# FSMN and ternary layer on one core: first 1/std, W1 rounding, tap sums, projection order and filter constant rearranged

**Profile.** How to read it: one execution, slowest core, us unless ns; L and a number is a source line. 1 busy time by engine, 2 the same in 40 slices (tenths; PEclk the granted TensorE clock), 3 DMA queues, 4 the chain that set the end, 5 groups by cost and what they waited for, 6 DMA issues and landing times.

```text
span 105.4 us, 3273 instructions
## 1 busy us (share of the span) xinstructions
PE 100.0 (95%) x1304; PEld 92.1 (87%) x1304; DVE 85.8 (81%) x182; ACT 66.4 (63%) x140; POOL 61.4 (58%) x104
## 2 busy tenths in 40 slices
PE   6987999999999999999999999999999999999990
PEld 6965699886989898888989899999999999999980
DVE  0679999899999989746953409999999999999961
ACT  5176179458988988887802513444899599999000
POOL 7928637659897979498754040000265439999500
PEclk9999999999999999999999999999999999999999
DMA  2999801388959929980000000000000002657996
GB/s 58 289 354 202 220 28 31 101 299 257 244 72 148 158 43 180 153 167 23 0 0 6 0 6 6 0 6 6 0 6 6 0 0 78 221 199 242 311 340 212
DMA packets 29210, 12.31 MB, mean 117 GB/s; under 512 B 19426, under 2 KB 29196, under 8 KB 29196
## 3 DMA queue, kind: packets, MB, share of 16 engines
q1 hardware_dynamic: 29196, 12.11, 45.7%
HBM read 7.78 MB, written 4.33 MB: 115 GB/s over the span
## 4 chain that ended last, share of the span: by engine, by line
PE 85%; DVE 6%; DMA 4%; SPq 1%; ACT 1%; issue 0%
PE xT_ps L786 10%; PE y_ps L786 10%; PE o_ps L715 8%; PE o_ps L716 7%; PE pT_ps L691 6%; PE pT_ps L699 6%; PE pT_ps L692 6%; PE xT_ps L681 4%; DMA W<-in_L_attn_W_dram 4%; PE pT_ps L799 2%; PE pT_ps L801 2%; PE pT_ps L807 2%; PE o_ps L799 2%; PE o_ps L801 2%; PE xT_ps L801 2%; PE xT_ps L807 2%
## 5 line engine op out<-in xcount | busy, mean ns | idle before, releaser
L304 POOL TENSOR_TENSOR lo<-p,hi 128x512 fp32r<-128x512 f32 x14 | 18.0, 1305 | 18.5 <-ACT hi L439 18.5
L298 POOL TENSOR_TENSOR x<-x,ffn 128x512 f32<-128x512 f32 x16 | 20.4, 1292 | 6.7 <-ACT ffn L361 6.7
L517 DVE STREAM_TRANSPOSE p<-pT_ps 128x512 f32<-128x512 f32 x16 | 17.1, 1112 | 4.7 <-PE pT_ps L699 4.7
L614 DVE STREAM_TRANSPOSE p<-T 128x512 f32<-128x512 f32 x16 | 16.9, 1100 | 0.0
L715 PE MATMUL o_ps<-wT,hi 128*128 128x256 f32 x64 | 16.5, 293 | 0.0
L329 ACT ACTIVATE xn<-x,shift,rstd 128x256 f32<-128x256 f32 x26 | 13.7, 591 | 3.9 <-POOL shift L281 3.9
L716 PE MATMUL o_ps<-wT,lo 128*128 128x256 f32 x64 | 15.7, 282 | 0.0
L469 DVE BATCH_NORM_STATS2 stats<-x 128x6 f32<-128x256 f32 x32 | 11.3, 409 | 3.6 <-DMA x<-n_L_attn_input_data_dram 3.6
L691 PE MATMUL pT_ps<-hi,W1h 128*128 128x512 f32 x32 | 12.9, 402 | 0.8 <-ACT hi L354 0.8
L263 POOL MEMSET T<- 128x768 f32 x16 | 11.2, 738 | 3.3 <-DVE xn L529 3.3
L361 ACT ACTIVATE ffn<-o_ps,alpha 128x512 f32<-128x512 f32 x16 | 10.5, 683 | 3.8 <-PE o_ps L716 3.8
(11 more groups left out here) (103 smaller groups left out, 209.4 us busy)
## 6 DMA issues: line engine op xcount, KB each, us to landing
out_dram<-x SPq DMA_DIRECT2D x15, 256.0 KB, 2.5
x<-n_L_attn_input_data_dram SPq DMA_DIRECT2D x7, 512.0 KB, 6.3
T<-padded_taps SPq DMA_DIRECT2D x16, 128.0 KB
x<-n_L_attn_input_data_dram SPq DMA_DIRECT2D x2, 256.0 KB, 2.9
W<-in_L_attn_W_dram SPq DMA_DIRECT2D x2, 256.0 KB, 3.8
ffn<-in_L_ffn_weight_dram SPq DMA_DIRECT2D x1, 256.0 KB, 4.0
out_dram<-x SPq DMA_DIRECT2D x2, 128.0 KB, 2.1
T<-padded_taps SPq DMA_DIRECT2D x8, 28.0 KB
```

The lines of the kernel that those rows point to most:

```text
L298: nc.gpsimd.tensor_tensor(at, at, ffn[u][:, :].rearrange("p (t c) -> p t c", t=2), ALU.add).then_inc(ffn_added[u], 1)
L304: nc.gpsimd.tensor_tensor(ylo[h][k % PAIRS][:, :], yT[h][:, k * N:(k + 1) * N], yhi[h][k % PAIRS][:, :].bitcast(f32), ALU.subtract).then_i ...
L517: V.transpose(dst.rearrange("p r b n -> p (b n) r"), pT_ps[h][:, :].rearrange("p (n i) -> p n i", i=L)[:, :, ::-1]).then_inc(p_done[h], 1)
L614: V.transpose(yT[h][:, k * N:(k + 1) * N].rearrange("p (n i) -> p n i", i=L), src).then_inc(turned[h], 1)
```

**Starting point.**

| | before |
|---|---|
| median of 3 runs (lowest to highest) | 107.48 us (107.28 to 107.94) |
| profiled execution, its own time | 107.2 us |
| span of its trace | 105.4 us |
| TensorE matmuls busy | 100.0 us (95%) |
| VectorE busy | 85.8 us (81%) |
| ScalarE busy | 66.4 us (63%) |
| GpSimd busy | 61.4 us (58%) |
| granted TensorE clock | 1.0 of full speed throughout |

**Reference program.**

```python
xn = _layernorm(x)                        # over the 256 columns, eps 1e-5
# branch 1
p = xn @ W1 + bias1                       # 256 x 256
M = 40                                    # memory_weights: (41, 256)
band = depthwise causal conv of p with memory_weights[1:]
total = p.sum(over the sequence)
band_sum = sum of the last 40 rows of p
attn = (band + memory_weights[0] * (total - band_sum)) @ W2 + bias2
# branch 2
delta = 0.7 * mean(abs(weight))
t = where(weight > delta, 1, where(weight < -delta, -1, 0))
ffn = xn @ (t * alpha).T + bias
out = x + attn + ffn
```

**Modification.** VectorE makes the 1/std of the first two tiles behind the statistics of the third tile, and the fourth tile's statistics after it; it also rounds W1, which ScalarE did. The tap sums go ahead of the first projection, and their operands are loaded from ScalarE's queue. From chunk 2 on the projection's rounded part is multiplied half by half of its outputs, where it went by halves of its inputs. VectorE normalises two of the four tiles of chunk 3. The constant is made at once in the order of the outputs, from permuted copies of W1 and of the memory weights (`W1out`, `mwout`, permuted on the host), so that the matmul by the permutation and the copy behind it are gone. The last feed-forward and the totals stand ahead of the filter's tiles, not between them.

```diff
             sp.dma_start(ident[:, :], ident_in).then_inc(ident_loaded, 16)
             sp.dma_start(w, w_in.rearrange("(h p) d -> p h d", p=P)).then_inc(w_loaded, 16)
             load_x(1)
-            sp.dma_start(mw[0:TAPS + 1, :], mw_in).then_inc(mw_loaded, 16)
-            sp.dma_start(mw[TAPS + 1:TAPS + 2, :], b1_in.rearrange("(a c) -> a c", a=1)).then_inc(mw_loaded, 16)
-            sp.dma_start(tapsum[:, :], tapsum_in).then_inc(mw_loaded, 16)
             sp.dma_start(b1rep[:, :], b1rep_in).then_inc(b1rep_loaded, 16)
...
                 load_x(k)
+            sp.dma_start(W1out[:, :, :], W1out_in.rearrange("(h p) c -> p h c", p=P)).then_inc(W1out_loaded, 16)
...
-            sp.dma_start(perm[:, :], perm_in).then_inc(perm_loaded, 16)
...
             nc.scalar.activation(warm[:, :], ones[:, 0:1], ACT.Sqrt)
+            act.dma_start(mw[0:TAPS + 1, :], mw_in).then_inc(mw_loaded, 16)
+            act.dma_start(mw[TAPS + 1:TAPS + 2, :], b1_in.rearrange("(a c) -> a c", a=1)).then_inc(mw_loaded, 16)
+            act.dma_start(tapsum[:, :], tapsum_in).then_inc(mw_loaded, 16)
+            act.dma_start(mwout[:, :], mwout_in).then_inc(mw_loaded, 16)
             root(1, 0, slice(0, 2))
-            act.wait_ge(W1_loaded, 16)
-            nc.scalar.activation(W1h[:, :, :], W1[:, :, :], ACT.Copy).then_inc(W1h_done, 1)
+            act.wait_ge(shift_done, 1)
+            normalise_tile(0, 0, 0).then_inc(xn_first[0], 1)
             root(2, 0, slice(2, CH))
-            normalise_first(0, 0)
+            normalise_tile(0, 0, 1).then_inc(xn_first[0], 1)
             act.wait_ge(w_loaded, 16)
             nc.scalar.activation(wneg, w, ACT.Abs, accum_out=wabs[:, 0:1]).then_inc(wabs_done, 1)
             x_high(0)
...
-                if k + 2 < CHUNKS:
+                if k + 2 == FIRST:
+                    normalise_first(k + 2, k % 2)
+                elif k + 2 < CHUNKS:
                     normalise(k + 2, k % 2)
...
-            take_ffn(LATER, [0])
+            take_ffn(LATER)
             take_y(0)
-            take_ffn(LATER, [1])
             take_y(1)
             take_y(2)
             take_y(3)
-            act.wait_ge(consty_done, 1)
+            act.wait_ge(consty_done, KH)
...
-            tile_statistics(0, 0, range(2, CH))
+            tile_statistics(0, 0, [2])
             invert(1, 0, a)
-            aggregate(0, 0, range(2, CH))
             newton_a(1, 0, a)
             newton_b(1, 0, a)
             newton_c(1, 0, a)
             shifts(1, 0, a)
+            tile_statistics(0, 0, [3])
+            aggregate(0, 0, range(2, CH))
+            dve.wait_ge(W1_loaded, 16)
+            V.tensor_copy(W1h[:, :, :], W1[:, :, :]).then_inc(W1h_done, 1)
             invert(2, 0, b)
             newton_a(2, 0, b)
             newton_b(2, 0, b)
...
                     x_low(k + 1)
+                if k + 2 == FIRST:
+                    normalise_rest(k + 2, j)
 
             for k in range(1, CHUNKS - 2):
                 first_phase(k, k % 2)
...
             for h in range(KH):
-                V.tensor_scalar(const[:, h, :], total[:, h, :], sums[:, h, C_MW0:C_MW0 + 1], b1sum[:, h:h + 1],
-                                ALU.mult, ALU.add).then_inc(const_done, 1)
+                V.tensor_scalar(consty[:, h, :], total[:, h, :], sums[:, h, C_MW0:C_MW0 + 1], b1sum[:, h:h + 1],
+                                ALU.mult, ALU.add).then_inc(consty_done, 1)
             dve.wait_ge(W2h_done, 1)
             V.tensor_tensor(W2l[:, :, :], W2[:, :, :], W2h[:, :, :].bitcast(f32), ALU.subtract).then_inc(W2l_done, 1)
-            dve.wait_ge(perm_mm, 1)
-            V.tensor_copy(consty[:, :, :], pT_ps[0][:, 2 * KH * B:3 * KH * B].rearrange("p (h b) -> p h b", h=KH)
-                          ).then_inc(consty_done, 1)
 
             def from_filter_layout(h, k):
 
...
             def transposes(k, j):
-                pe.wait_ge(xn_done, k - FIRST + 1)
+                pe.wait_ge(xn_done, k - FIRST)
                 for h in range(KH):
...
 
             def project_high(k, halves=range(KH)):
 
-                for d in range(KH):
-                    pe.wait_ge(hi_done[d], k + 1)
-                    for h in halves:
+                for a in range(KH):
+                    for c in halves:
+                        h, d = (a, c) if k >= 2 else (c, a)
+                        if h == halves[0]:
+                            pe.wait_ge(hi_done[d], k + 1)
                         if d == 0:
                             pe.wait_ge(p_done[h], k)
                         mm(pT_ps[h][:, :], W1h[:, d, h * P:(h + 1) * P], hi[buf[k]][d][:, :], start=(d == 0), stop=False)
...
             pe.wait_ge(wabs_done, 1)
             mm(y_ps[1][:, 0:1], ones[:, :], wabs[:, :], start=True, stop=True).then_inc(wsum_mm, 1)
 
+            pe.wait_ge(mw_loaded, 16 * 4)
+            for h in range(KH):
+                mm(y_ps[0][:, h * TAPS:(h + 1) * TAPS], mw[:, h * P:(h + 1) * P], tapsum[:, 0:TAPS], start=True, stop=True)
+            for h in range(KH):
+                last = mm(y_ps[0][:, KH * TAPS + h * C_Y:KH * TAPS + (h + 1) * C_Y], mwout[:, h * P:(h + 1) * P],
+                          tapsum[:, TAPS:TAPS + C_Y], start=True, stop=True)
+            last.then_inc(taps_mm, 1)
             pe.wait_ge(W1h_done, 1)
             pe.wait_ge(W1l_done, 1)
 
...
                 for o in range(KH):
                     last = nc.tensor.transpose(y_ps[1][:, d * D + o * P:d * D + (o + 1) * P], tern[:, o, d * P:(d + 1) * P], ident[:, :])
             last.then_inc(wT_mm, 1)
-            pe.wait_ge(mw_loaded, 16 * 3)
-            for h in range(KH):
-                mm(y_ps[0][:, h * TAPS:(h + 1) * TAPS], mw[:, h * P:(h + 1) * P], tapsum[:, 0:TAPS], start=True, stop=True)
-            for h in range(KH):
-                last = mm(y_ps[0][:, KH * TAPS + h * C_Y:KH * TAPS + (h + 1) * C_Y], mw[:, h * P:(h + 1) * P],
-                          tapsum[:, TAPS:TAPS + C_Y], start=True, stop=True)
-            last.then_inc(taps_mm, 1)
             pe.wait_ge(wT_done, 1)
             feed_forward(0, [0])
             first_transposes(1, 1)
...
             for k in range(2, CHUNKS - 1):
                 project(k)
-                transposes(k + 1, (k + 1) % 2)
+                if k + 1 == FIRST:
+                    first_transposes(k + 1, (k + 1) % 2)
+                else:
+                    transposes(k + 1, (k + 1) % 2)
                 if k < LATER:
                     feed_forward(k)
             project(CHUNKS - 1)
...
                     elif u == 1:
                         last.then_inc(first_half_used, 1)
 
-            feed_forward(LATER, [0])
+            feed_forward(LATER)
+            pe.wait_ge(p_done[0], CHUNKS)
+            pe.wait_ge(xsum_done, 1)
+            pe.wait_ge(W1out_loaded, 16)
+            for h in range(KH):
+                for d in range(KH):
+                    last = mm(pT_ps[0][:, B * h:B * h + B], W1out[:, d, h * P:(h + 1) * P], xsum[:, d, :],
+                              start=(d == 0), stop=(d == KH - 1))
+            last.then_inc(total_mm, 1)
             pe.wait_ge(pads_done, 1)
             pe.wait_ge(T_loaded[0], 16 * Q * LAGS)
-            pe.wait_ge(p_done[0], CHUNKS)
-            filter_tiles(0, SET)
-            pe.wait_ge(xsum_done, 1)
-            for h in range(KH):
-                for d in range(KH):
-                    last = mm(pT_ps[0][:, B * h:B * h + B], W1[:, d, h * P:(h + 1) * P], xsum[:, d, :],
-                              start=(d == 0), stop=(d == KH - 1))
-            last.then_inc(total_mm, 1)
-            feed_forward(LATER, [1])
-            filter_tiles(SET, 2 * SET)
-            pe.wait_ge(perm_loaded, 16)
-            pe.wait_ge(const_done, KH)
-            mm(pT_ps[0][:, 2 * KH * B:3 * KH * B], perm[:, :], const[:, :, :].rearrange("p h b -> p (h b)"),
-               start=True, stop=True).then_inc(perm_mm, 1)
-            filter_tiles(2 * SET, SETS * SET)
+            filter_tiles(0, SETS * SET)
 
             pe.wait_ge(W2l_done, 1)
-            pe.wait_ge(consty_done, 1)
             output_half(0, 0)
             for u in range(2):
                 pe.wait_ge(o_taken[u], CHUNKS)
...
     b1 = np.asarray(inputs["L0_attn_bias1"]).reshape(2, 4, 32).transpose(1, 0, 2).reshape(4, 1, 64)
-    perm = np.zeros((128, 128), np.float32)
-    perm[np.arange(128), np.arange(128).reshape(2, 2, 16, 2).transpose(3, 1, 2, 0).reshape(128)] = 1
-    return laid, {"b1rep": np.broadcast_to(b1, (4, 32, 64)).reshape(128, 64), "perm": perm}
+    out_order = np.arange(256).reshape(2, 2, 2, 16, 2).transpose(0, 4, 2, 3, 1).reshape(256)
+    mwout = np.concatenate([np.asarray(inputs["L0_attn_memory_weights"]), np.asarray(inputs["L0_attn_bias1"])[None, :]])
+    return laid, {"b1rep": np.broadcast_to(b1, (4, 32, 64)).reshape(128, 64),
+                  "W1out": np.asarray(inputs["L0_attn_W1"])[:, out_order], "mwout": mwout[:, out_order]}
 
```

(12 more changed lines are left out.)

**Outcome.** New time over old: 1.0315, so slower.

| | before | changed |
|---|---|---|
| median of 6 runs each (lowest to highest) | 107.94 us (107.28 to 108.93) | 113.28 us (110.82 to 114.03) |
| ratio, 95% interval | | 1.0315 (1.0227 to 1.0402) |
| profiled execution, its own time; span | 107.2 us; 105.4 us | 113.0 us; 111.2 us |
| mean granted TensorE clock of the profiled execution | 1.0 | 0.966 |
| TensorE matmuls busy | 100.0 us (95%) | 101.7 us (91%) |

The kernel became slower by 3.2%.

What follows compares the result with a forecast made beforehand. From 14.6 us on TensorE's instructions were taken to bound the kernel, before that its wait for the first layer norm. 107.48 + 0.4 - 0.23 - 0.2 - 0.32 = 107.1 us, range 106.4 to 107.9.

Steps and rivals of the forecast that it cites:

- into TensorE's idle time: Start: the tap sums, about 1.0 us from 13.56 to 14.54, move into TensorE's idle time ahead of the projection.
- The start, "+0.4": Up to 14.6 us, where TensorE waits for the first tiles' layer norm: net cost of the change +0.4 us.
- second pair of tiles: Start: second pair normalised 0.3 to 0.5 us later, after the fourth tile's statistics and VectorE's W1 rounding; projection equally later.
- waiting for the ternary weights: Start: TensorE will wait for ScalarE's copy of the ternary weights, 0.6 us, which the tap sums stood over.
- The normalisations of chunk 3, "-0.2": Chunk 3's transposes at 26.32, held 0.2 us by ScalarE's four normalisations; VectorE sharing them gains 0.2 us.
- strongest way to slower: Around 23 us, busy VectorE gets 1.2 us more work and TensorE waits for all: 108.4 us; slower overall 0.07.
- The halves in order, "-0.23": Projection 2: its second half, begun at 23.68 behind VectorE's transpose, needs it two matmuls later, gaining 0.23 us.
- The permutation, "-0.32": The permutation matmul on TensorE goes away, gaining 0.32 us.
- feed-forward and totals only change places: Last feed-forward and totals, moved ahead of the filter's tiles, only change places; no term in the sum.

**Why the prediction was wrong.**

The prediction was 107.1 us, 0.4% faster, with 107.9 as its upper end; the kernel became 3.2% slower (ratio 1.0315, 1.0227 to 1.0402).

**The main cause of the loss was in no term of the sum.** The diff moves three loads from SyncE's queue, where they came behind x of chunk 1, to ScalarE's, and adds one. The prediction moved the tap sums "into TensorE's idle time" and never asked what their operands' loads would do to x of chunk 0, in flight at the same moment: it put them at nothing. The transfers were issued from 1.01 us on, while those of x, issued from 0.73 on, were still under way. The second half of x of chunk 0 was there at about 6.9 us instead of 4.55 at the latest, TensorE stood idle for 2.4 us, and after that idle time and the sparse work behind it its granted clock went down to 0.5, the lower level of 1.2 GHz, from about 11.5 to 18.3 us. At that clock the tap sums and the projection took 7.2 us (11.39 to 18.54), where they took 4.1 (9.38 to 13.43) at full clock, 2.4 GHz, with the long transfer split; so about 3 of the 5.1 us by which the feed-forward began late are the clock's.

With these loads alone moved in the kernel before, it took 110.73 us against 107.67 (ratio 1.0331), by the ratios as much as the whole change. With the 41 rows of memory weights split into transfers of 32, 8 and 1 rows, and nothing else altered, that cost was gone (1.0009), and the changed kernel came down from 1.0315 to 1.0078 at a clock of 0.984 or more. So it was the shape of one transfer, and not the volume, by which the 90 KB of the four loads delayed x by 2.3 us. Between 2.3 and 3.9 us the DMA engines of the kernel before moved 312 GB/s, at which 90 KB take 0.3 us; and from 3.9 to 4.7 us, with half of x of chunk 0 still missing, those of the changed kernel were busy only 0.53 of the time and moved 147 GB/s. How the shape does it is argued. The Trainium skill, "DMA: Bandwidth & Descriptors", section "Why a DMA increments its semaphore by 16 and not by 1", says that a transfer runs on the largest number of engines up to 16 that divides the slowest dimension of both its sides. For 41 rows that is one engine. With the 27 GiB/s per engine that the Trainium skill gives there under "Specifications", the 41 KB hold this engine for some 1.4 us, an estimate, and the share of x on the same engine would have to take turns with them; the 2.3 us by which x was late are more than that. The packets of ScalarE's queue (100 with the transfer whole, 124 with it split) and the kernels with the transfer split agree with the rule; no run here shows the load of a single engine.

**The start, "+0.4".** The forecast's terms were the second pair of tiles normalised 0.3 to 0.5 later, tap sums of 1.0 moved out of the way and 0.6 of waiting for the ternary weights. They add up to about 0, so the +0.4 does not follow from them. The late second pair was right: with the loads, the tap sums and ScalarE's normalising of chunk 3 all as they were before, that pair was normalised at 7.88 us instead of 7.63 and the first projection began at 9.98 instead of 9.73, so +0.25. The wait for the ternary weights came as forecast, 0.69 us. But the tap sums do not fit into idle time: TensorE was idle for 0.75 us ahead of the projection, they take 1.0, and with the long transfer split, so that x is in time, the projection behind them began at 10.36. The feed-forward then began at 14.78 instead of 14.54, so the start cost +0.24 there; that this is near +0.4 is in part luck. With the loads split the changed kernel stands at 1.0078; with loads and tap sums at their old places, at 1.0023, so the early loads and tap sums together bring no gain even when x is in time.

**The normalisations of chunk 3, "-0.2".** This step failed in its sign. VectorE was given two tiles that should take it 0.74 us, and took 2.2 to 2.9 in the traces of the four kernels that had this part, each time while GpSimd added the feed-forward to x. With the loads and tap sums at their old places, taking it out was worth 1.06% (1.0023 against 0.9917), about 1.1 us. The forecast took ScalarE's lateness as the only price and VectorE's own duration as fixed. The prediction's strongest way to slower, VectorE's extra 1.2 us of work at 108.4 us, named the engine, but the time was lost to standing still. The Trainium skill, "SBUF — State Buffer", section "SBUF: two separate sides", says that GpSimd shares a pair of ports with VectorE's operations in a two-port mode or with two SBUF inputs, that whichever starts first holds the pair for its whole instruction, and that the other stands still. The overlap in the trace agrees: the two normalisations took 0.92 and 2.04 us in the changed kernel instead of 0.41 each, and the pair ended within 0.9 us of GpSimd's second addition in all four traces. Which mode they ran in no run shows, and no run moved the additions apart from them, so the ports as the cause are argued.

**The halves in order, "-0.23".** The gap was closed, as forecast: with the loads, the tap sums and ScalarE's normalising of chunk 3 as they were before, the matmuls of projection 2 (the product with W1 for chunk 2) start 0.23 us apart throughout, where before two of them started 0.44 and 0.34 apart. But there the transposes of chunk 3 waited 0.34 us for ScalarE and started at 26.54 instead of 26.32, so the gain was not kept.

**The permutation, "-0.32", and "feed-forward and totals only change places".** Mis-sized: in the same kernel, which took 106.88 us against 107.84, the stretch from the last projection to the end of the filter shrank by 1.31 us (25.14 to 23.83). Besides the permutation's 0.32, two sets of filter tiles that now follow others unbroken took 2.62 us instead of 2.78, and the totals lost 0.19; some 0.4 us in the last two sets no run explains. This is where the 0.8% gain of that kernel comes from.

**What to carry to other kernels.**

Before a load is moved earlier or to another queue, ask what is in flight at that moment and how the load's rows divide: a small transfer with an awkward row count, 41 here, can hold up a large one that the first compute needs. TensorE's idle time at the start is paid twice when the clock falls behind it. And before elementwise work goes from ScalarE to VectorE, look at what GpSimd does in the same microseconds.

**What the runs showed of the hardware.**

- A transfer written behind an activation in ScalarE's program was issued at 1.01 us, while the function table was still loading (0.72 to 2.00) and before the activation itself (2.02). Its place in the source did not hold it back.
- Loads moved to an early place, with 41 rows of 1 KB in one transfer, cost 3.3%; with these rows as 32, 8 and 1, nothing that could be measured (ratio 1.0009, 0.998 to 1.0039).
- TensorE was idle for 2.38 us and then busy for 1.26 of the 2.07 us up to 11 us, and its granted clock was 0.5 in the two slices behind that. With the loads of the changed kernel put back on SyncE's queue, one and the same kernel ran at a mean clock of 0.969 in some executions and at 0.997 in another.
